# Attention in pairs of value rounds, scores and maxima alternating, and eight products with Wo inside the last head

**Profile.** The page is one execution under the profiler, slowest core; times in us unless marked ns, Lnnn a source line. Parts: engine busy times, 40 slices in busy tenths (PEclk is TensorE's granted clock), DMA queues, the critical chain, the costliest instruction groups (busy, mean ns, idle before and its releaser), DMA issues.

```text
span 4509.5 us, 85283 instructions
## 1 busy us (share of the span) xinstructions
PE 3907.1 (87%) x21344; PEld 2270.5 (50%) x21344; DVE 2760.9 (61%) x5837; ACT 1819.8 (40%) x3526; POOL 2777.2 (62%) x2251
## 2 busy tenths in 40 slices
PE   2989999876989999687899999669899999659998
PEld 1754444345744444256644444357544444347776
DVE  2767677445757767365667766366666775446665
ACT  1335555522345555332355555223355555211111
POOL 2757788723768778615678878407677877305554
PEclk7989999987989999898999999889999999879999
DMA  5443333242533333333433332424423332439997
GB/s 188 157 137 83 89 94 99 52 166 99 176 105 94 77 94 100 111 108 133 160 85 95 89 91 75 148 97 152 138 76 93 86 97 63 169 102 246 257 257 194
DMA packets 305622, 555.81 MB, mean 123 GB/s; under 512 B 59892, under 2 KB 99956, under 8 KB 301812
## 3 DMA queue, kind: packets, MB, share of 16 engines
q1 hardware_dynamic: 283640, 491.91, 36.1%
q0 software_dynamic: 21504, 58.40, 5.5%
HBM read 318.15 MB, written 174.85 MB: 109 GB/s over the span
## 4 chain that ended last, share of the span: by engine, by line
PE 54%; issue 16%; POOL 13%; SPq 5%; DMA 5%; DVE 4%; ACT 2%; POOLq 1%; DVEq 0%; ACTq 0%
PE PS L1232 13%; PE PS L1184 11%; PE PS L1208 8%; PE PS L1338 6%; PE PS L1262 5%; POOL Sm L925 4%; PE PS L1349 4%; POOL qs L898 3%; POOL t L895 3%; SPq L664 3%; DMA QK<-mT 2%; SPq L697 2%; POOL hTl L873 2%; PE PS L1275 2%; PE PS L1211 1%
## 5 line engine op out<-in xcount | busy, mean ns | idle before, releaser
L1046 ACT ACTIVATE Pt<-PS 128x512 f32<-128x512 f32 (+3 forms) x2560 | 1226.7, 535 | 1138.6 <-PE PS L1208 664.7
L1481 DVE TENSOR_REDUCE part<-PS 128x1 f32<-128x512 f32 x1536 | 1018.0, 686 | 706.6 <-PE PS L1184 704.5
L925 POOL TENSOR_TENSOR Sm<-Pt 128x512 f32<-128x512 f32 (+3 forms) x960 | 1029.5, 1076 | 480.1 <-ACT Pt L1046 356.6
L1184 PE MATMUL PS<-QK 96*128 96x512 f32 (+3 forms) x2560 | 920.5, 423 | 114.8 <-DVE part L1481 47.6
L1232 PE MATMUL PS<-Pt,V 128*32 128x512 f32 (+3 forms) x5120 | 949.7, 554 | 62.4 <-POOL Sm L925 62.3
L1236 PE MATMUL PS<-Sm,onesv 128*32 128x512 f32 (+3 forms) x1920 | 865.4, 533 | 0.0
L1208 PE MATMUL PS<-QK 97*128 97x512 f32 (+3 forms) x2560 | 818.7, 392 | 39.7 <-DMA QK<-mT 31.6
L1184 PEld LDWEIGHTS PS<-QK 96*128 96x128 f32 x2560 | 418.2, 191 | 821.0 <-DVE part L1481 355.5
L925 POOL TENSOR_TENSOR Sm<-Sm,Pt 128x512 f32<-128x512 f32 (+1 forms) x640 | 711.8, 1112 | 50.2
L1477 DVE CUSTOM_DVE_ANT_0 PS<-PS,consts 128x128 f32<-128x128 f32 (+3 forms) x1024 | 499.7, 494 | 105.8 <-PE PS L1184 102.3
L1208 PEld LDWEIGHTS PS<-QK 97*128 97x128 f32 x2560 | 486.7, 195 | 150.8 <-issue 54.0
(11 more groups left out here) (165 smaller groups left out, 4705.1 us busy)
## 6 DMA issues: line engine op xcount, KB each, us to landing
QK<-qkd SPq DMA_DIRECT2D x720, 128.0 KB, 3.1
qkd<-st SPq DMA_DIRECT2D x64, 1024.0 KB, 4.5
Wg<-wgu SPq DMA_DIRECT2D x48, 768.0 KB, 4.8
o<-od SPq DMA_DIRECT2D x448, 64.0 KB, 2.0
W<-wd SPq DMA_DIRECT2D x4, 6144.0 KB, 17.5
Wd<-wdn SPq DMA_DIRECT2D x48, 384.0 KB, 5.8
xin<-x SPq DMA_DIRECT2D x16, 1024.0 KB, 7.5
vd<-vst SPq DMA_DIRECT2D x16, 1024.0 KB, 6.1
```

Of the source, the lines that this page charges most:

```text
L925: nc.gpsimd.tensor_tensor(total, of[0][:, first:CH] if i == 1 else total, of[i][:, first:CH], ALU.add).then_inc(sum_done, 1)
L1046: nc.scalar.activation(Pt[:, t % NPT, first:CH], S2[t % NS2][:, first:CH], ACT.Exp, scale=SCALE).then_inc(exp_done, 1)
L1184: mm(s1[:, 0:w], QK[0:3 * HD, hh % 2, 0, qb * P:(qb + 1) * P], QK[0:3 * HD, hh % 2, 1, c * CH:c * CH + w], start=True, stop=True).then_inc ...
L1481: v.reduce_max(part[:, qb, cc:cc + 1], s1[:, 0:w], AX.X).then_inc(s1_dve, 1)
```

**Starting point.**

| | us |
|---|---|
| time, median of 3 runs | 4518.87 (4517.97 to 4528.74) |
| profiled execution, its own time | 4511.35 |
| its span in the profile | 4509.5 |
| TensorE busy | 3907.1 (87%) |
| GpSimd busy | 2777.2 (62%) |
| VectorE busy | 2760.9 (61%) |
| ScalarE busy | 1819.8 (40%) |

**Computes.**

```python
h = _layernorm(x) * (1 + ca) + sa
q, k, v = split(h @ Wqkv.T + bqkv); q, k = rope(q), rope(k)      # 16 heads of 32
att = softmax(where(causal, q @ k.T / sqrt(32), -inf))
x = x + ga * ((att @ v) @ Wo.T + bo)
h = _layernorm(x) * (1 + cb) + sb
logits = h @ gate_weight.T                                        # 48 of 128 kept, top 8
y = experts(h, top 8 of softmax(logits), at most 192 tokens for each expert)   # silu(g) * u, then down
x = x + gb * y
```

**Change tried.** The unit of the stream is now a pair of value rounds. For each pair the stream has its four to six score tiles, each followed by one of the things that stand beside (a maximum of the next head, or a step of its rows), then the row sums of both rounds on GpSimd, then the two value rounds of the pair before, back to back. GpSimd has four buffers for its sums where it had three. The copies, joins, reciprocals and divisions are placed by rounds.

In the last head the eight products with Wo of chunks 0 and 1 stand in the stream, in the PSUM banks that the maxima used, with their residual additions and statistics on VectorE; the norm of chunk 0 is done there as well. For this, the transfers of the other groups and of x for chunks 0 and 1 are issued before the last head, and the offset is added to x in the last head but one. The join of the last chunk, its four reciprocals and its division stand at the start of the routing, which begins with the turned rows of chunk 0 and holds only the eight products of chunks 2 and 3. The load of W is issued once the last chunk is divided. The cut diff leaves out functions that were only moved and the same renumbering on the other engines.

```diff
 def plan():
-    tiles = [(qb, c, min(CH, (qb + 1) * P - c * CH)) for qb in range(NT) for c in range(qb // TPC + 1)]
-    units = [(j, kb) for j in range(NCH) for kb in range(0, TPC * (j + 1), 2)]
-    return tiles, units
-TILES, UNITS = plan()
-NTILE, NU = len(TILES), len(UNITS)
-ENDS = [max(u for u in range(NU) if UNITS[u][0] == j) for j in range(NCH)]
+    return [(qb, c, min(CH, (qb + 1) * P - c * CH)) for qb in range(NT) for c in range(qb // TPC + 1)]
+TILES = plan()
+NTILE = len(TILES)
 SHAPES = ((2, 2), (3, 2, 3), (3, 3, 3, 3), (3, 3, 3, 3, 2, 2))
 ROUNDS = [(j, tuple(range(sum(shape[:r]), sum(shape[:r + 1])))) for j, shape in enumerate(SHAPES) for r in range(len(shape))]
 NR = len(ROUNDS)
-NPT, NSM, LAG = 12, 3, 3
+NPT, NSM, LAG = 12, 4, 3
 N_JOIN = 2 * NCH - 1
 NS1 = NS2 = 3
 NCK = NCH * NG
...
 FIRST_ROUND = [min(r for r in range(NR) if ROUNDS[r][0] == j) for j in range(NCH)]
 LAST_ROUND = [max(r for r in range(NR) if ROUNDS[r][0] == j) for j in range(NCH)]
-DUE = [tile_at(j, ks[-1]) // 2 + LAG for j, ks in ROUNDS]
 LAST_USE = {(j, i): r for r, (j, ks) in enumerate(ROUNDS) for i in range(len(ks))}
 N_SUM = sum(len(ks) - 1 for _, ks in ROUNDS)
 SUMS = [sum(len(ks) - 1 for _, ks in ROUNDS[:r + 1]) for r in range(NR)]
...
 FIRST_HALF = sum(qb < NT // 2 for qb, _, _ in TILES)
 LAST_CHUNK = sum(qb < NT - TPC for qb, _, _ in TILES) + 8
 TILES_FROM = 2
+FIRST_TILES_FROM = 4
+OUT_AT = (8, 9, 10, 11, 12, 13, 14, 16)
 def stream():
-    closing = [[] for _ in range(NU * H + 16)]
-    beside = [[] for _ in range(NU * H)]
+    closing = [[] for _ in range(NR * H + 12)]
+    beside = [[] for _ in range(NR * H)]
+    negated = {}
     for i in range(LAST_CHUNK, NTILE):
         beside[(i - LAST_CHUNK) // 4].append(("max", 0, i))
     beside[2].append(("most", 0, 1))
     beside[3] += [("row", 0, 1), ("negated", 0, 1)]
     for hh in range(1, H):
-        at = NU * (hh - 1) + TILES_FROM
+        late = TILES_FROM if hh > 1 else FIRST_TILES_FROM
+        at, span = NR * (hh - 1) + late, NR + 1 - late
         for i in range(NTILE):
-            beside[at + i * NU // NTILE].append(("max", hh, i))
+            beside[at + i * span // NTILE].append(("max", hh, i))
             if i in (FIRST_HALF - 1, NTILE - 1):
-                half, n = int(i >= FIRST_HALF), at + i * NU // NTILE
+                half, n = int(i >= FIRST_HALF), at + i * span // NTILE
                 beside[n + 1].append(("most", hh, half))
                 beside[n + 2].insert(0, ("row", hh, half))
-                closing[n + 2].append(("negated", hh, half))
-    ends = {NU * hh + ENDS[j]: (hh, j) for hh in range(H) for j in range(NCH)}
-    for n, (hh, j) in ends.items():
-        closing[n + LAG].append(("copy", hh, j))
-        if hh % GH == GH - 1:
-            closing[n + 7].append(("join", hh // GH, j))
-            for i in range(TPC):
-                closing[n + 7 + i].append(("inverse", hh // GH, j, i))
-            closing[n + 7 + TPC].append(("scale", hh // GH, j))
-    due = [[] for _ in range(NU * H + 16)]
+                negated[n + 2] = ("negated", hh, half)
+    for n, step in negated.items():
+        beside[n].insert(2, step)
     for hh in range(H):
-        for r in range(NR):
-            due[NU * hh + DUE[r]].append(("value", hh, r))
-            beside[min(NU * hh + DUE[r] - LAG, NU * H - 1)].append(("plus", hh, r))
-    closing[NU * (H - 3)].append(("fold",))
-    closing[NU * H + 2].append(("widen", 0))
-    closing[NU * H + 6].append(("widen", 1))
+        for j in range(NCH):
+            n = NR * hh + LAST_ROUND[j] + LAG
+            closing[n].append(("copy", hh, j))
+            if hh == H - 1 and j < NCH - 1:
+                closing[n + 2] += [("join", NG - 1, j), *(("inverse", NG - 1, j, i) for i in range(TPC))]
+                closing[n + 3].append(("scale", NG - 1, j))
+            elif hh % GH == GH - 1 and hh < H - 1:
+                closing[n + 3].append(("join", hh // GH, j))
+                for i in range(TPC):
+                    closing[n + 3 + i // 2].append(("inverse", hh // GH, j, i))
+                closing[n + 5].append(("scale", hh // GH, j))
+    last = NR * (H - 1)
+    for i, t in enumerate(OUT_AT):
+        closing[last + t].append(("out", *divmod(i, TPC)))
+        if i == TPC - 1:
+            closing[last + t].append(("moments",))
+    closing[last + NR].append(("normed",))
+    closing[NR * (H - 3)].append(("fold",))
+    closing[NR * (H - 2) + 1].append(("widen", 0))
+    closing[NR * (H - 2) + 7].append(("widen", 1))
     out = []
-    for n in range(NU * H + 16):
-        if n < NU * H:
-            out.append(("score", *divmod(n, NU)))
-        out += due[n]
-        if n < NU * H:
-            out += beside[n]
-        out += closing[n]
+    for n in range(0, NR * H + 12, 2):
+        if n < NR * H:
+            here = [divmod(n, NR), divmod(n + 1, NR)]
+            tiles = [("score", hh, r, k) for hh, r in here for k in ROUNDS[r][1]]
+            aside = beside[n] + beside[n + 1]
+            for i in range(max(len(tiles), len(aside))):
+                out += tiles[i:i + 1] + aside[i:i + 1]
+            out += [("plus", *of) for of in here]
+        if 2 <= n < NR * H + 2:
+            out += [("value", *divmod(n - 2, NR)), ("value", *divmod(n - 1, NR))]
+        out += closing[n] + closing[n + 1]
     return out
-NV, NPT_B = NR * H, 2 * NU * H
+NV, NPT_B = NR * H, NTILE * H
 def moved(nn):
...
 def routing():
-    out = [("out", 0, t) for t in range(TPC)] + [("stat", 0), ("norm", 0)]
+    out = [("join", NG - 1, NCH - 1)]
     for j in range(NCH):
         more = j + 1 < NCH
-        if more:
+        if j and more:
             out += [("out", j + 1, 0), ("out", j + 1, 1)]
         out += [("turn", j, ct) for ct in range(KT)] + [("logit", j)]
         if j:
             out.append(("slot", j - 1))
+        else:
+            out += [("inverse", NG - 1, NCH - 1, i) for i in range(TPC)] + [("scale", NG - 1, NCH - 1), ("widen", 2)]
         out.append(("gate", j))
+        if j and more:
+            out += [("out", j + 1, 2), ("out", j + 1, 3)]
         if more:
-            out += [("out", j + 1, 2), ("out", j + 1, 3), ("stat", j + 1)]
+            out.append(("stat", j + 1))
+        if j == 0:
+            out.append(("widen", 3))
         out += [("back", j, t) for t in range(TPC)] + [("old", j, 0), ("old", j, 1), ("new", j)]
         if more:
             out.append(("norm", j + 1))
...
                     g, h = divmod(hh, GH)
                     if hh >= 2:
-                        wait_apart(sp, s2_ready, NPT_B * b + 2 * NU * (hh - 1))
+                        wait_apart(sp, s2_ready, NPT_B * b + NTILE * (hh - 1))
                     if hh < H:
                         for j in range(NCH):
                             stack(hh, j, qkd[b, g, h * HD:(h + 1) * HD, :, j * CH:(j + 1) * CH])
+                    max_row(hh - 1, 1)
                     if hh >= 2:
                         move(hh - 2, NCH - 1)
-                    max_row(hh - 1, 1)
                     move(hh - 1, 0)
                     if h == 0 and g == NG - 1:
                         output_weights()
...
                     if h == 1 and hh > 1:
                         store_group(g - 1, range(NCH - 1, NCH))
                     move(hh - 1, 2)
+                    if hh == H - 2:
+                        for j in range(2):
+                            load_attention(j)
+                            load_tokens(j)
                     if h == 1 and g + 1 < NG:
                         load_values(g + 1)
                     if h == 0 and g < NG:
                         store_group(g - 1, range(1))
+                store_tokens(0)
+                load_attention(2)
+                load_tokens(2)
                 move(H - 1, NCH - 1)
-                def load_attention(j):
-                    wait_apart(sp, ot_out[j], 16 * (NG - 1) * (b + 1))
-                    for g in range(NG - 1):
-                        sp.dma_start(otc[:, j % 2, g], otd[b, g, :, j * CH:(j + 1) * CH]).then_inc(y_in[j % 2], 16)
-                def load_tokens(j):
-                    sp.dma_start(xc[:, j % 2], x[b, j].rearrange("(t p) c -> p t c", p=P)).then_inc(c_in[j % 2], 16)
-                for j in range(2):
-                    load_attention(j)
-                    load_tokens(j)
                 meet(sp, 2 * b + 2)
-                def store_tokens(j):
-                    ci = NCH * b + j
-                    wait_apart(sp, y_used, TPC * (ci + 1))
-                    sp.dma_start(out[bass.ds(ci * CH, CH), :].rearrange("(t p) c -> p t c", p=P), x1[:, j % 2]).then_inc(x1_out[j % 2], 16)
                 def store_rows(j):
...
                     wait_apart(sp, n_sb, ci + 1)
                     sp.dma_start(table[bass.ds(ci * CH, CH), C:GATE].rearrange("(t p) c -> p t c", p=P), gN[:, :, :]).then_inc(g_out, 16)
+                store_tokens(1)
+                load_attention(3)
+                load_tokens(3)
```

(135 more changed lines are left out.)

70 lines of the change are left out of this document (20 added, 50 removed).

**Outcome.** The edit saved 3.1% of the run time.

The changed kernel takes 4381.59 us (median of 4 runs, 4374.84 to 4383.56), the kernel before 4522.53 us (4517.97 to 4528.74) in the same comparison: ratio 0.9685, 95% interval 0.9667 to 0.9702, 141 us less. The profiled execution has a span of 4381.8 us for 4509.5.

A forecast was written before the change was run, and what follows sets the result against it. TensorE was taken to set the pace in steady attention. A net 29 us a batch, 118 us in all, around the last heads plus about 20 us in steady attention gave 4381 us, between 4300 and 4465.

The forecast's parts named there:

- Steady attention: Heads ahead of each batch's last: same instructions, fewer matmul-mode changes and evenly spread maxima save about 20 us in all.
- The 0.3 us a head: Steady attention: saving per head from fewer whole/column-split changes and evenly spread maxima, about 0.3 us, 20 us in all.
- What goes from behind the last head: Behind each batch's last head: wait and six Wo products leave, 48.9 us, plus two routing products, 6.9; together 55.8 us.
- The other 6.9 us: Routing: the two products with Wo left for it leave that path too, 2 x 3.43 = 6.9 us a batch.
- The price in the last head: Last head of each batch: eight products added, 27.4 us, about 8 us of them filling idle time.
- The 7 us taken off for what comes back: Per batch: 7 us lost to in-order waits for joins, four reciprocals, the last join before the gates, additions to x.
- All but the stream: Last head and work behind it: 55.8 - 27.4 + 8 - 7 = 29 us a batch, 118 us in all.
- The way to slower: 60 steady heads: value pairs wait for two rounds' sums, GpSimd limits, 2.5 us more each, 4550 us; slower 0.08.

**Why the total was right and its parts were wrong.**

The forecast was 4381 us, and 4381.59 us was measured, but that agreement is luck: its two main terms were wrong by large amounts and cancelled. The main cause of the outcome is the new stream of attention (value rounds in pairs, scores and maxima one by one): with it alone, and the work behind the last head placed as it was, the kernel took 4419.5 us against 4529.2 us, 110 us less (ratio 0.9757). The forecast gave it 20 us. For all the rest of the change it forecast 118 us; from that kernel to the changed one it is 38 us (33 by the ratios).

**Steady attention, 20 us forecast, 110 measured.** That TensorE sets the pace there was right. The 0.3 us a head behind it came from no row, and its bound was the idle time of the matmuls ahead of the maxima, 114.8 us in the whole span, of which "at most a fraction" could come back. The forecast read all of that as waits for the reducer on VectorE; the row gives the reducer 47.6 us and a transfer of queries and keys 30.3. And a matmul is counted as busy until its modelled end, so a late start behind a late weight load hides in that. The weight loads of the maxima show the wait: they stood idle for 821.0 us, 542 us of that for VectorE. The starts give its size: with two maxima in a row the second started 0.34 us after the first (median in heads 3 to 14 of the four batches), while a score behind a maximum started after 0.23 us. With scores and maxima one by one, each kind has a tile of the other in between while its own three banks are emptied, and starts come every 0.24 us. In those 48 heads a maximum stood directly behind a maximum 960 times before the change and 312 times after it; 648 fewer, at 0.10 us each, make an estimate of 65 us of the 86 us by which they became shorter (1857.0 to 1771.4). With the change made except that two scores are followed by two maxima, the kernel took 75 us longer (4456.8 us), with 53 us more of waits of the weight loads for VectorE and 69 us more for ScalarE. With single value rounds in place of pairs it took only 26 us longer (4408.0 us). So the order of the tiles is the larger part, and the pairing, which the forecast named first, the smaller. The idle time of the weight loads in total does not size a gain, though: with single value rounds it was 959.5 us for scores and maxima, 486.8 us of it for ScalarE, almost the 971.8 us of the kernel before, and with two scores and two maxima in turn 905.1 us, in the slower kernel of the two.

The pairing's gain per switch shows in starts. TensorE of the changed kernel in steady attention:

```profile
1502.40 0.61 PE L1293 MATMUL PS<-Pt,V 128*32 128x512 f32 x3
...
1502.83 0.60 PE L1293 MATMUL PS<-Pt,V 128*32 128x512 f32 x3
...
1503.38 0.51 PE L1269 MATMUL PS<-QK 97*128 97x512 f32 x1
```

One value pass follows another after 0.43 us, a score tile follows one after 0.55 us, and one such switch in two is gone. The Trainium skill, page "TensorEngine Tiling (Array Packing)", section "Key Properties", says that changing the tiling mode, and not just the tile, drains TensorE. The trace agrees in direction, with 0.12 us more at this switch; but a whole-array tile also loads more weights (194 ns for its load, 111 ns for that of a value pass, in the mean), and no run parts the two. Of what a pair saves, some is lost where the values begin: a value round came 0.33 us behind a maximum with single rounds and 0.40 us in the changed kernel (medians).

**What goes from behind the last head, 55.8 us a batch forecast, 43.4 measured.** From the last value to the first turned rows it is 5.4 us for 48.8. The other 6.9 us, two products that leave the routing, gave nothing: the routing takes 134.1 us for 133.8. They used to run beside VectorE's choice of the top eight in chunk 0; now TensorE has idle stretches there (2.60 and 1.75 us in the second batch), and the first two products of chunk 2 start 20.5 us after the first turned rows where it was 21.5. They then take 8.2 us (1880.31 to 1888.54, granted clock 0.84) where it was 7.0 us (1945.26 to 1952.21, clock 1.00). (Two products start 3.44 us apart, 1916.84 - 1913.40, and not 3.43; 27.4 and 6.9 us stand but for 0.1 us.)

**The price in the last head, 19.4 us forecast, 19.6 measured.** It takes 63.8 us for 44.2, so 27.4 us of products less some 8 us of filled idle time came out. Part of that is luck: the stream alone had taken this head to 42.4 us, and against that the price is 21.4 us. TensorE stood 5.16 us ahead of the first product, until the division of chunk 0, and GpSimd is busy for 39.56 us of 64 where it was 36.44 of 44, since its sums come later in a longer head.

**The 7 us taken off for what comes back, at least 12.5 measured.** They were put on joins, reciprocals and additions. What cost was something else: the last head but one takes 50.0 us for 37.5 (for 34.8 to 35.3 with the same stream and no early transfers). The 3.5 MB that were moved ahead of it delay the small transfers behind them. TensorE stood 9.48 us for the queries and keys of the last head, with the granted clock at 0.86 over that head where it was 1.00 with the transfers behind. Part of that is SyncE's own time: it issued the eight transfers from 1739.18 us on and began with the queries and keys only at 1744.29, 5.1 us later. And they landed later. From issue to landing the twelve transfers of queries and keys took, first in the changed kernel and then in the one with products and transfers behind the last head (median us at the end of the line):

```profile
QK<-qkd SPq DMA_DIRECT2D x12, 128.0 KB, 8.2
QK<-qkd SPq DMA_DIRECT2D x12, 128.0 KB, 3.1
```

Issued behind the queries and keys, the same transfers held the negated maxima instead, for 11.61 us, and the kernel took 4400.7 us. With the transfers and additions early and the products behind the last head it took 4393.6 us, 42 us more than with both behind.
**All but the stream, 118 us forecast, 38 measured.** With the same stream on both sides, a batch gains 43.5 us behind the last head (48.9 to 5.4) and 1.3 us in the routing, and pays 21.4 us in the last head and 14.7 us in the one before. More than that, products left behind the last head would have been better: 4351.8 us, 30 us less than the changed kernel. This is the step of reasoning that failed, beside the size of the first term. TensorE's wait of 25.25 us ahead of the first product behind the last head was taken as the price of having the products there, until "the last rows are moved, divided and joined". It was the price of a barrier: GpSimd had to add to x twice, join and divide before any engine could pass, and the first four products need none of the last chunk. Its work at that place in the kernel before:

```profile
1886.88 4.49 POOL L910 TENSOR_TENSOR xc<-xc,rows 128x2048 f32<-128x2048 f32 x1 [11.45 <-DMA xc<-x]
...
1893.89 4.49 POOL L910 TENSOR_TENSOR xc<-xc,rows 128x2048 f32<-128x2048 f32 x1
...
1898.34 1.26 POOL L942 TENSOR_TENSOR ot<-ot,den 128x512 f32<-128x512 f32 x1
```

It waited for x to land, then worked for 12.7 us until 1899.6, 9.0 us of that on the additions, which the forecast left out of the wait. With those steps behind the barrier and products, transfers and additions behind the last head, the wait was 9.05 us, for the transfer of the other groups, and the kernel took 4351.8 us (ratio 0.9626, interval 0.9599 to 0.9652, clear of the changed kernel's 0.9667 to 0.9702). So the parts are: stream 110 us less, last join and additions behind the barrier 59 to 68 less, products with their transfers and additions 27 to 30 more. These are steps from one kernel to the next, so that they add up to the whole is no test of them.

**The way to slower** was that value pairs would wait for the sums of two rounds. They don't: value matmuls waited 19.3 us for GpSimd in the whole span, 62.3 before, although GpSimd is busy for 86 to 87 us in 100. Nor was there as much room as the forecast read: the 70.46 us in 100 that it gave GpSimd before the change is one stretch, and the stretches beside it had 85.70 and 88.02.

Left open: how much of the 15 us in the last head but one is the two additions and how much the transfers, since no run moved the additions alone; the trace shows 9.48 us of it as the wait for queries and keys, and the first addition falls within that wait (1748.53 to 1753.02). Four buffers for the sums in place of three were in every run with the new stream, so their share of the 110 us is not known. The later load of W stayed in every run as well.

**What to carry to other kernels.**

Where TensorE looks busy for 96% with short tiles, read the idle time of its weight loads by releaser to find a wait, size it by the times from start to start, and put tiles that two engines empty one after the other, not in twos. Before work is moved into an earlier stage to fill a wait, find what ends that wait: if it is a barrier, first put behind it what only a later step needs. A total that comes out right says nothing of its terms. A bulk transfer moved ahead of a stage that lives on small transfers is paid for there, in whichever small one stands behind it.

**What the runs showed of the hardware.**

A column-split value pass was followed by another after 0.43 us and by a whole-array score after 0.55 us. Transfers of 128 KB issued behind 3.5 MB of others landed after 8.2 us in the median where it was 3.1, and a small transfer behind them held TensorE for 9.5 to 11.6 us, whether it was queries and keys or the negated maxima. The granted clock of TensorE was 0.86 over the head with the 9.48 us of waiting and 1.00 over the same head without it. More surprising was how little the pairs of value rounds gave (4 us in 534 over 14 heads) beside the order of score and maximum tiles (17 us).
